# The MLP's up products of a two-layer graph network: one chain at a time, or two chains side by side

### Which function is being tuned?

```python
nx = _ln(x, ln1_g, ln1_b)                      # per node
q, k, v = nx @ wq + bq, nx @ wk + bk, nx @ wv + bv          # 8 heads of 32
attn = softmax(q k^T / sqrt(HD) + bias)        # masked by adj
x1 = x + (attn v) @ wo + bo
n2 = _ln(x1, ln2_g, ln2_b)
x  = x1 + gelu(n2 @ w1 + b1) @ w2 + b2         # w1 is 256x1024, w2 1024x256
for k in range(2):                             # the second network
    q, kk = x @ Wq[k].T + bq[k], x @ Wk[k].T + bk[k]
    attn = masked_softmax(q kk^T / sqrt(FF))
    x = layer_norm(x + (attn x) @ Wc[k].T, ln_g[k], ln_b[k])
```

### What does the change do?

`m_up`, `m_gelu` and the two `h_lo` take a pair of chains p and one chunk f of the hidden layer, where they took one chain and two chunks. One product has the rows of both chains as its moving side, 512 columns for one load of weights; the bank used is that of chain 2p + f % 2. One gelu pass of 512 columns with one bias column does a chunk of both chains, and one pass each makes its high part and its remainder. `m_down` of either chain waits for the chunks of both. The lists of calls of all four compute engines are in a new order (TensorE's list is shown from the first MLP call on), and the load of w2 is issued ahead of the moves of k.

```diff
+            load_2()
             move_k(1)
             move_k(2)
             move_k(3)
-            load_2()
             load_l()
...
-            def m_up(g, k):
-
+            def m_up(p, f):
+
+                g, k = 2 * p + f % 2, f // 2
                 pe.wait_ge(w_lo_later, k + 1)
-                job = f"m_h{k}"
-                if k == 0:
-                    wait_hi(g, "m_xT")
-                dst = wait_empty(pe, g, job)
-                for n in range(2):
-                    f = 2 * k + n
-                    last = product(dst[:, n * ROWS:(n + 1) * ROWS], lambda c, s: w_1[s][:, c, f * P:(f + 1) * P],
-                                   lambda c, s: xT[s][:, g, c, :], range(DC), False,
-                                   (lambda: wait_lo(g, "m_xT")) if f == 0 else None)
-                last.then_inc(is_filled(g, job), 1)
+                if f == 0:
+                    for member in range(2):
+                        wait_hi(2 * p + member, "m_xT")
+
+                def wait_both_lo():
+                    for member in range(2):
+                        wait_lo(2 * p + member, "m_xT")
+
+                dst = wait_empty(pe, g, f"m_h{k}")
+                last = product(dst[:], lambda c, s: w_1[s][:, c, f * P:(f + 1) * P],
+                               lambda c, s: xT[s][:, 2 * p:2 * p + 2, c, :], range(DC), False,
+                               wait_both_lo if f == 0 else None)
+                last.then_inc(is_filled(g, f"m_h{k}"), 1)
 
             def m_down(g, t):
+                pair = (g // 2 * 2, g // 2 * 2 + 1)
+
                 def wait_h_lo():
-                    for half in range(2):
-                        pe.wait_ge(h_ready[half][g], FC // 4)
+                    for member in pair:
+                        for half in range(2):
+                            pe.wait_ge(h_ready[half][member], FC // 4)
 
                 if t == 0:
                     pe.wait_ge(w_lo_later, 2 * QUARTERS)
-                    pe.wait_ge(gelu_done[g], FC // 2)
+                    for member in pair:
+                        pe.wait_ge(gelu_done[member], FC // 2)
...
             m_turn(0)
-            a_out(1)
-            a_v(3)
+            a_scores(3, 0)
+            a_scores(3, 1)
+            m_turn(1)
             a_turn_p(2, 0)
             m_up(0, 0)
             m_up(0, 1)
-            a_scores(3, 0)
-            a_scores(3, 1)
-            m_turn(1)
+            a_turn_p(2, 1)
             m_up(0, 2)
             m_up(0, 3)
-            a_turn_p(2, 1)
+            m_up(0, 4)
+            m_up(0, 5)
+            a_values(2)
+            m_up(0, 6)
+            m_up(0, 7)
+            a_out(2)
+            m_down(1, 0)
+            m_down(1, 1)
+            a_turn_p(3, 0)
+            m_down(0, 0)
+            m_down(0, 1)
+            a_turn_p(3, 1)
+            l_turn(1, 0)
+            l_turn(0, 0)
+            a_values(3)
+            l_qk(1, 0)
+            a_out(3)
+            l_xw(1, 0)
+            l_scores(1, 0)
+            l_qk(0, 0)
+            m_turn(2)
+            l_xw(0, 0)
+            m_turn(3)
+            l_scores(0, 0)
+            l_turn_p(1, 0)
+            l_mix(1, 0)
             m_up(1, 0)
             m_up(1, 1)
...
-            def m_gelu(g, k):
-
+            def m_gelu(p, f):
+
+                g, k = 2 * p + f % 2, f // 2
                 src = wait_filled(act, g, f"m_h{k}")
                 if k >= 2:
 
                     act.wait_ge(h_ready[k % 2][g], k // 2)
-                for n in range(2):
-                    f = 2 * k + n
-                    at = slice(n * ROWS, (n + 1) * ROWS)
-                    last = nc.scalar.activation(hf[g][:, k % 2, at], src[:, at], ACT.Gelu, bias=col["b1"][:, f:f + 1])
-                last.then_inc(is_drained(g, f"m_h{k}"), 1)
+                nc.scalar.activation(hf[g][:, k % 2], src[:], ACT.Gelu, bias=col["b1"][:, f:f + 1])\
+                    .then_inc(is_drained(g, f"m_h{k}"), 1)
                 wait_drained(act, g, f"m_h{k}")
-                if g >= 2 and k == 0:
-
-                    wait_filled(act, g - 2, "m_y")
-                nc.scalar.activation(hT[0][:, g % 2, 2 * k:2 * k + 2].rearrange("p f r -> p (f r)"), hf[g][:, k % 2],
+                if p == 1 and f == 0:
+
+                    for member in range(2):
+                        wait_filled(act, member, "m_y")
+                nc.scalar.activation(hT[0][:, :, f, :], hf[g][:, k % 2].rearrange("p (m r) -> p m r", m=2),
                                      ACT.Identity).then_inc(gelu_done[g], 1)
...
-            def h_lo(g, k):
-
+            def h_lo(p, f):
+
+                g, k = 2 * p + f % 2, f // 2
                 dve.wait_ge(gelu_done[g], k + 1)
-                h = [hT[s][:, g % 2, 2 * k:2 * k + 2].rearrange("p f r -> p (f r)") for s in range(2)]
-                tt(h[1], hf[g][:, k % 2], h[0].bitcast(F32), ALU.subtract).then_inc(h_ready[0][g], 1)
+                tt(hT[1][:, :, f, :], hf[g][:, k % 2].rearrange("p (m r) -> p m r", m=2),
+                   hT[0][:, :, f, :].bitcast(F32), ALU.subtract).then_inc(h_ready[0][g], 1)
```

More of the change, by code:

```diff
@@ L584, in _ @@
             a_qk(1, 0)
+            a_scores(0, 1)
             a_qk(1, 1)
-            a_scores(0, 1)
             a_v(1)
@@ L589, in _ @@
             a_qk(2, 1)
+            a_turn(3)
             a_scores(1, 0)
-            a_turn(3)
             a_scores(1, 1)
@@ L595, in _ @@
             a_v(2)
+            a_qk(3, 0)
             a_values(0)
             a_scores(2, 0)
-            a_out(0)
             a_turn_p(1, 0)
             a_turn_p(1, 1)
+            a_out(0)
+            a_values(1)
+            a_qk(3, 1)
+            a_out(1)
             a_scores(2, 1)
-            a_values(1)
-            a_qk(3, 0)
-            a_qk(3, 1)
+            a_v(3)
             m_turn(0)
-            a_out(1)
-            a_v(3)
+            a_scores(3, 0)
+            a_scores(3, 1)
+            m_turn(1)
             a_turn_p(2, 0)
@@ L625, in _ @@
[L625 to L643, removed]
+            m_up(1, 4)
@@ L644, in _ @@
+            l_turn(1, 1)
+            l_turn_p(0, 0)
+            m_up(1, 5)
+            m_up(1, 6)
+            m_up(1, 7)
+            l_mix(0, 0)
+            l_qk(1, 1)
             m_down(2, 0)
-            m_turn(3)
             m_down(2, 1)
-            l_turn_p(1, 0)
-            m_up(3, 0)
+            m_down(3, 0)
             l_turn(2, 0)
[L650 to L655, removed]
+            m_down(3, 1)
@@ L656, in _ @@
             l_qk(2, 0)
+            l_turn(3, 0)
             l_xw(2, 0)
             l_scores(2, 0)
[L659 to L665, removed]
             l_qk(3, 0)
             l_xw(3, 0)
+            l_turn_p(2, 0)
+            l_turn(0, 1)
             l_scores(3, 0)
+            l_mix(2, 0)
+            l_xw(1, 1)
+            l_scores(1, 1)
+            l_turn_p(3, 0)
@@ L669, in _ @@
             l_qk(0, 1)
+            l_mix(3, 0)
             l_xw(0, 1)
-            l_turn_p(3, 0)
+            l_turn_p(1, 1)
+            l_scores(0, 1)
             l_turn(2, 1)
[L673 to L676, removed]
+            l_mix(1, 1)
+            l_qk(2, 1)
+            l_xw(2, 1)
             l_turn_p(0, 1)
-            l_scores(1, 1)
-            l_qk(2, 1)
+            l_scores(2, 1)
+            l_turn(3, 1)
             l_mix(0, 1)
-            l_xw(2, 1)
@@ L682, in _ @@
[L682 to L685, removed]
             l_qk(3, 1)
@@ L884, in _ @@
             split_1(0)
+            split_1(1)
+            a_q(1)
             a_full(2)
-            a_q(1)
             a_hi(2)
@@ L892, in _ @@
             a_q(2)
+            split_1(2)
+            a_full(3)
+            a_hi(3)
+            split_1(3)
             a_k_flat(2)
-            a_full(3)
             a_copy_p(0, 0)
             a_copy_p(0, 1)
-            split_1(1)
             a_exp(1, 0)
             a_exp(1, 1)
+            split_2(0)
             a_hi_o(0)
-            a_hi(3)
-            a_v(2)
-            split_1(2)
             a_copy_p(1, 0)
             a_copy_p(1, 1)
+            a_v(2)
+            a_q(3)
+            a_hi_o(1)
+            a_k_flat(3)
+            split_2(1)
+            split_2(2)
             a_exp(2, 0)
[L907 to L910, removed]
+            a_v(3)
+            a_exp(2, 1)
             m_hi(0)
-            a_exp(2, 1)
-            a_v(3)
+            split_2(3)
+            m_hi(1)
             m_gelu(0, 0)
             m_gelu(0, 1)
[L916 to L920, removed]
             a_copy_p(2, 0)
+            m_gelu(0, 2)
             a_copy_p(2, 1)
-            m_gelu(0, 2)
-            m_gelu(1, 0)
+            m_gelu(0, 3)
+            m_gelu(0, 4)
+            m_gelu(0, 5)
             a_hi_o(2)
-            m_gelu(0, 3)
+            m_gelu(0, 6)
+            m_gelu(0, 7)
+            a_exp(3, 0)
+            a_copy_p(3, 0)
             split_l(0)
             split_l(1)
+            a_exp(3, 1)
+            a_copy_p(3, 1)
```

(188 more changed lines are left out.)

4 lines of the change are left out of this document (removed).

### What does the profiler show before the change?

One profiled execution on the slowest core, in us unless ns is written; L12 is line 12 of the kernel. 1 busy time (PEld: TensorE's weight loads), 2 busy tenths in 40 slices (PEclk: granted clock), 3 DMA queues, 4 the chain that ended last, 5 costly groups with the idle time before them and its releaser, 6 DMA issues.

```text
span 154.4 us, 3312 instructions; the slowest of 8 cores (151.9 to 154.4 us)
## 1 busy us (share of the span) xinstructions
PE 140.6 (91%) x1218; PEld 130.7 (85%) x1218; DVE 99.3 (64%) x253; ACT 104.8 (68%) x246; POOL 86.3 (56%) x116
## 2 busy tenths in 40 slices
PE   5998999969999999999999999999999999998500
PEld 5997889667899799999999999999999999997200
DVE  6369999896986231945912551623994857684893
ACT  3175996896668699984766758698674488777300
POOL 7506349966596969897299098003530200358960
PEclk9999999999999999999999999999999999999965
DMA  5899602020003770000000000000000000000224
GB/s 96 216 322 331 130 0 70 21 54 0 0 22 78 246 240 36 0 4 0 0 0 4 0 0 4 0 2 0 6 0 0 0 4 0 0 0 4 68 68 136
DMA packets 3999, 8.35 MB, mean 54 GB/s; under 512 B 656, under 2 KB 2448, under 8 KB 3600
## 3 DMA queue, kind: packets, MB, share of 16 engines
q1 hardware_dynamic: 3984, 8.14, 18.5%
HBM read 6.30 MB, written 1.05 MB: 48 GB/s over the span
## 4 chain that ended last, share of the span: by engine, by line
PE 88%; DVE 7%; issue 2%; ACT 1%; POOL 0%; DVEq 0%; POOLq 0%; ACTq 0%
PE bank L339 40%; PE bank L343 19%; PE bank L458 5%; PE bank L351 5%; PE bank L570 4%; PE bank L370 4%; PE bank L482 3%; PE bank L469 2%; PE bank L552 2%; DVE res L1381 2%; DVE st L1213 1%; PE bank L561 1%; DVE res L1369 1%; DVE res L1388 1%; ACT scratch L742 1%
## 5 line engine op out<-in xcount | busy, mean ns | idle before, releaser
L1025 POOL TENSOR_SCALAR rstd<-mv 128x2 f32<-128x2 f32 x16 | 5.8, 362 | 34.5 <-DVE mv L1222 34.2
L1068 POOL TENSOR_TENSOR hT_lo<-scratch,hT_hi 128x512 fp32r<-128x512 f32 x8 | 10.7, 1340 | 16.7 <-ACT hT_hi L832 16.7
L339 PE MATMUL bank<-xT_hi,w_hi 128*128 128x256 f32 x64 | 17.5, 295 | 0.0
L339 PE MATMUL bank<-xT_hi,w_lo 128*128 128x256 f32 x64 | 16.7, 283 | 0.0
L1228 DVE TENSOR_TENSOR xT_lo<-bank,xT_hi 128x512 fp32r<-128x512 f32 x12 | 8.2, 686 | 12.7 <-ACT xT_hi L812 7.0
L339 PE MATMUL bank<-w_hi,hT_hi 128*128 128x256 f32 x64 | 16.0, 289 | 0.0
L826 ACT ACTIVATE scratch<-bank,cols 128x256 f32<-128x256 f32 x32 | 13.3, 468 | 3.5 <-PE bank L343 2.0
L339 PE MATMUL bank<-w_lo,hT_hi 128*128 128x256 f32 x64 | 15.7, 283 | 0.0
L343 PE MATMUL bank<-xT_lo,w_hi 128*128 128x256 f32 x64 | 13.0, 284 | 0.0
L1213 DVE BATCH_NORM_STATS2 st<-res 128x6 f32<-128x256 f32 x32 | 12.0, 417 | 0.7 <-DMA res<-x 0.4
L339 PEld LDWEIGHTS bank<-w_hi,hT_hi 128*128 128x128 f32 x64 | 12.2, 191 | 0.1
(11 more groups left out here) (125 smaller groups left out, 457.6 us busy)
## 6 DMA issues: line engine op xcount, KB each, us to landing
res<-x SPq DMA_DIRECT2D x4, 256.0 KB, 6.6
raw_b<-w SPq DMA_DIRECT2D x1, 1024.0 KB, 10.1
raw_a<-w SPq DMA_DIRECT2D x1, 1024.0 KB, 6.8
raw_b<-w_net SPq DMA_DIRECT2D x1, 1024.0 KB, 5.9
out<-res SPq DMA_DIRECT2D x8, 128.0 KB, 1.8
rows<-row_vectors SPq DMA_DIRECT2D x1, 768.0 KB, 12.8
kT<-scratch SPq DMA_DIRECT2D x12, 64.0 KB, 2.1
raw_a<-wvo SPq DMA_DIRECT2D x1, 512.0 KB, 7.1
```

The source lines that it names most:

```text
L339: mm(dst, lhs(t, a), rhs(t, b), start=(n == 0 and b + a == 0), stop=False)
L1068: nc.gpsimd.tensor_tensor(h[1], hf[g][:, k % 2], h[0].bitcast(F32), ALU.subtract)\
```

### How fast was the old version?

| what | before |
|---|---|
| time, median of 3 (lowest to highest) | 155.53 us (155.5 to 155.64) |
| the profiled execution: its time, and the span on its slowest core | 156.31 us, 154.4 us |
| spans of the 8 cores | 151.9 to 154.4 us |
| granted TensorE clock, mean of each core | 0.975 to 0.979 |
| TensorE busy (PE) | 140.6 us, 91% of the span |
| ScalarE busy (ACT) | 104.8 us, 68% |
| VectorE busy (DVE) | 99.3 us, 64% |
| GpSimd busy (POOL) | 86.3 us, 56% |
| chain that ended last: share of PE, of DVE | 88%, 7% |

### Faster or slower?

Slower: a run takes 2.5% more time than it did.

The kernel became slower: 159.66 us against 155.58 us before in the same comparison, a ratio of 1.0246 (95% interval 1.0205 to 1.0287). The profiled execution of after took 159.95 us, with spans of 156.9 to 158.1 us on the 8 cores.

What follows compares the result with a forecast made beforehand. TensorE was taken to bound the kernel. Its terms, -1.3 + 2.4 - 0.9 = +0.2 us, with about 0.5 us of small waits taken off, gave -0.3 us: 155.2 us, range 153.2 to 157.4.

Steps and rivals of the forecast that it cites:

- TensorE bounds the kernel: Whole kernel: TensorE is 88% of the chain that ended last and hardly waits, with some 3 us of waits beyond its start.
- The wide products: Up products on TensorE: 192 become 96, each saving 13 ns for the change of weights, 1.3 us in all.
- The wait ahead of the first pair: First up call, behind its second chain's turn: TensorE waits about 1.5 us for scaling, high part and remainders.
- given back at the scores of chain 2: Scores of chain 2: other work now stands ahead of their 1.5 us wait; 0.9 us of it counted as saved.
- The wait ahead of the second pair: Up call of the second pair: TensorE waits about 0.9 us for its second chain's scaling and splits.
- ScalarE's shorter list: ScalarE, off the path: fewer gelu passes (3.2 us) and two fewer table loads should remove about 0.5 us of small waits.
- The other side: Slower case: pairing, down products waiting for eight chunks and delayed keys add 2 us of TensorE waits, 157.2 us; slower 0.39.

### Why was the prediction wrong?

The prediction was 155.2 us, a little faster, with a range to 157.4 us; 159.66 us was measured. The main cause of the slowdown: a paired up product cannot start before the second chain of its pair is through attention, normalisation, turn (a transposition on TensorE), scaling and split, and until then TensorE has too little other work. From the first score product to the first up product the kernel took 34.9 us after and 29.5 us before; chain 3's scores and chain 1's turn, moved ahead of it, explain 2.3 us, and 3.1 us are lost, of which 2.4 us are idle time of TensorE. With only chains 2 and 3 in pairs this stage stayed at 29.0 us, and the kernel took 1.3 us more than before. With only chains 0 and 1 in pairs it grew to 34.7 us, and the kernel took 4.5 us more. With these paired and the attention in its old order it was 35.1 us, so the new order of the attention calls is not the cause. No run moves the early load of w2 alone; in the trace it does not delay the keys that chain 3 waits for, whose moves began 0.08 us after their copy had ended, as before.

Step by step:

- That TensorE bounds the kernel held less than before: its share of the chain that ended last fell from 88% to 69%. It still takes its list in order, which is why the waits in it counted.
- The wide products were to save 1.3 us. A wide product takes 230 ns and two narrow ones 240 ns, 96 x 10 ns = 1.0 us by themselves. With the wide products taken apart again the stage behind the first up product grew by 1.8 us; 0.4 us of it is a wait for chain 1's remainder that the longer first products cover, and some 0.4 us have no name. The direction was right and the size somewhat small. The Trainium skill, "TensorE: Matmul & The Clock Gate", section "Wait — 56ns, not 53.3ns?", puts a warm product at its columns over 2.4 GHz and about 2.5 ns; by this it would be 109 ns and 216 ns, an estimate. The rows here have 120 and 230 ns, 11 and 14 ns more, and decide.
- The wait ahead of the first pair was to be 1.5 us, from chain 1's scaling and splits alone. In the trace the wait there was 0.9 us, in the mean of the cores too: right in kind, and smaller. What was missed lies in the calls ahead of it: 0.4 us at the turned probabilities of chain 2, 1.3 us at chain 3's scores, and 0.5 us at chain 3's query products, which the new list puts earlier.
- The step that failed most is the one that counted 0.9 us as given back at the scores of chain 2. That wait did go (0.8 us in the mean of the cores), but chain 3's scores got one of 1.3 us, because up products of chain 0 no longer fill the time that the moved keys and the copy of v need. Before, two up calls of chain 0 ran from 47.3 to 50.4 us, just there. The prediction looked at what stood between chain 1's turn and the first up call, and not at what the up calls themselves had been covering. So it had 1.5 - 0.9 = 0.6 us lost ahead of the first up product, and 3.1 us were lost.
- The wait ahead of the second pair was to be 0.9 us, and this term was too small as well. Behind the first up product the time rose by 1.3 us in spite of the 1.8 us of width, so about 3.1 us more are lost there than before. With only the second pair in pairs this stage took 2.1 us more. Some of it has a name in the trace: half a microsecond at the first mixing product of the graph layers, for its turned weights on ScalarE, 0.2 us at the first pair's down products, and 0.2 us for the first exponentials behind the second pair's gelu, which stand behind a table load of 1.28 us. TensorE's idle time in this stage rose by 1.3 us in all (from 1.7 to 3.0 us, mean of 8 cores). The rest is not idle time, and no run separates it.
- ScalarE's shorter list was to take off half a microsecond of small waits. Its busy time did fall by 5.4 us, near the 5.8 us reckoned from passes and table loads, but the three waits of half a microsecond that TensorE had near its end before (two at mixing products, one at turned weights) are all still there.
- The other side was given with 157.2 us: both chains held back, the down products waiting for all eight chunks, and the moved keys delayed by the early load of w2, 2 us in all. The first is what happened, at more than that size. The second cost 0.2 us at the first pair's down products. The third is not what the trace shows: the keys were moved no later than before, and the scores that need them came earlier.

Work of chain 0 alone as filler confirms the mechanism only in part. Two chunks of chain 0 made behind chain 1's turn, with its splits some calls earlier, gave 0.8 us back by the stages. Three chunks ahead of chain 3's scores, in the old order, took the wait at these scores away but put chain 1's turn 0.8 us later, and the kernel was 1.2 us slower; the granted clock then fell on all 8 cores, which by itself is worth about as much (1.1 to 1.6 us, an estimate from kernels in which it fell on some cores only). An order that fills the time without delaying chain 1 was not found. In the changed kernel chain 1's normalised rows were ready at 48.8 us and their turn ran at 50.1 us, behind chain 3's scores in the list; no run puts that turn first.

### What carries over to other kernels?

Before joining two streams to widen a product, ask which stream is ready first and what its work was covering: here 1.8 us of width cost 3.1 us ahead of the first joined product alone. A product that another engine's long chain must feed can be worth more as small calls that start early, if the engine that bounds the kernel would wait otherwise. Where filler stands matters: behind the turn that fed the second chain it gave 0.8 us back here, and ahead of it, in another order, it delayed that turn by 0.8 us.

### What did the runs show of the hardware?

TensorE's granted clock fell to its lower level on some cores and not on others with the same waits. In the profiled execution of after, with waits of 1.3, 0.4 and 0.9 us within 6 us (means of the cores), it stayed at 1.00 on all cores. With the wide up products taken apart into two of 256 columns each, which adds a wait of 0.4 us behind these, it fell on 3 of 8 cores (0.57 to 0.61 over 4 us): core 1 fell with waits of 1.28, 0.36, 0.94 and 0.38 us, and core 0 stayed at 1.00 with 1.29, 0.37, 0.93 and 0.38 us. With the first pair alone in pairs and the attention in its old order, with waits of 1.2 to 1.3 and 2.0 us on every core, it fell on 2 of 8 cores. With three chunks of chain 0 put ahead of chain 3's scores in that kernel, and waits of 1.8 and 1.2 us, it fell on all 8. So the waits alone do not tell which core falls. Where some cores of a kernel fell and others did not, the fall made the stage behind it 1.1 to 1.6 us longer. At the lower level, 1.2 GHz, a product of 512 columns took 430 ns instead of 230 ns. The Trainium skill, "TensorE: Matmul & The Clock Gate", section "Part 1: The HAM clock gate", says that idleness returns the array to 1.2 GHz and activity releases it; the traces agree in that each fall came behind waits, with 430 against 230 ns.
